# Sixteen-head causal attention on eight cores: products with V cut into pieces, and one of two causal selections moved to VectorE

## The chip, the cores and the metric

One Trainium2 chip, all 8 cores. Each core computes one of the eight sequences (512 tokens of 128 features) from beginning to end and exchanges nothing with the others. The metric is the device time of the slowest core, in microseconds.

## The reference, cut to what matters

Four stages follow one another, each of the form x = x + layernorm(stage(layernorm(x))): an attention by Fourier spectra, a mixture of eight experts, a causal attention, and a feed-forward layer whose weights are mixed by gates. The change touches only the third:

```
q = einsum('bse,hde->bshd', x, Wq) + bq        # S = 512, 16 heads of 8
k = ...; v = ...                               # the same with Wk, bk and Wv, bv
mask = triu(full((s, s), -inf), k=1)
scores = (einsum('bqhd,bkhd->bhqk', q, k) + mask) / sqrt(8)
attn = softmax(scores, axis=-1)
out = einsum('bhqk,bkhd->bqhd', attn, v)
```

## The kernel before, in words

A core holds the 512 tokens as four tiles of 128 rows. The attention works on four groups of four heads (G = 4, HG = 4; the code numbers them 0 to 3, so groups "two" and "three" of the title line of the change are g = 1 and g = 2, and the last is g = 3). For each group:

- Row maxima. TensorE makes query-by-key scores in bfloat16 into PSUM (`max_scores`, 11 banks a group), and VectorE takes their maxima (L1110, L1106). A small product turns the maxima of a group (`shift_turn`), ScalarE copies them (L466), and a DMA puts them into row 72 of Q (L293), so that the next product has the maximum already subtracted.
- Exponentials. `exp_scores(g, j)` fills bank j of ten with key-by-query scores: j = 0 to 3 are key tile 0 of the four heads (512 queries each), j = 4 to 7 hold key tiles 1 and 3 (384 and 128 queries), and j = 8, 9 hold key tile 2 of two heads (256 queries each). Each bank costs TensorE 512 columns. ScalarE takes two banks at a time (a pair) through Exp into `probs` in SBUF (L474): five pairs a group, 0 to 19 in all. Two or three pairs of banks are in use in turn: pair p from 15 on waits for the Exp of pair p-3, pair 14 for the last maximum.
- Causal selections. GpSimd sets the later keys of the diagonal 128x128 blocks of `probs` to zero with affine_select, in four parts a group (`drop_later_keys`, L385). Part 0 handles four blocks in one instruction, parts 1 to 3 handle two pairs of blocks in two instructions. The last part of a group needs its fifth pair, and covers key tile 2.
- Products with V. `weigh(g, key_tile)` multiplies the float32 `probs` with V for the four heads of the group. Each head writes 32 partitions of bank 6, with stationary blocks of 128x32. Key tiles 0, 1, 2 and 3 have 512, 384, 256 and 128 columns. Only bank 6 is used, so `weigh(g, 0)` waits for the copy of group g-1 out of it (`a_ot`).
- Outputs. VectorE copies bank 6 to SBUF (L1120; ScalarE for g = 0), TensorE turns the copy with four transposes into bank 7 (`turn_outputs`, L776), VectorE takes the reciprocal of the sums and multiplies (`divide`, L1089 and L1091). After g = 3 the layer norm follows at once.

TensorE's order is written out by hand. A loop over n = 0 to 49 issues `exp_scores` number n (n = 10 g + j, up to 39) and one bank of maxima, while there are any left, and behind them whatever a table puts at this n. The tables before are

```
WEIGH_AFTER = ((9, 0), (11, 1), (12, 3), (13, 2))    # last group: key tiles 0, 1, 3, 2 at n = 39, 41, 42, 43
WEIGH_TOGETHER = (13, 16, 13)                        # g = 0, 1, 2 whole, at n = 13, 26, 33
OUTPUTS_AFTER = 18                                   # turn_outputs(g) at n = 18, 28, 38, 48
```

All of TensorE's products are issued on L513 (a helper), so rows are told apart by their tiles: `probs,V` are the products with V, `Q,K` the scores for the exponentials, `k_in_group,q_in_place` and `causal,ident` those for the maxima, `ident,mx` the turn of the maxima.

Of the kernel before, what the change touches and what calls it, by code (L numbers as in the profile page):

```python
# [15 lines left out]
ALU = mybir.AluOpType  # L16
# [3 lines left out]
P = 128  # L20
# [13 lines left out]
G, HG = 4, 4  # L34
# [3 lines left out]
NEXP = 10  # L38
# [8 lines left out]
LATE_PAIR = 14  # L47
SHIFT_TURN = 2
SHIFT_AFTER = 2
WEIGH_AFTER = ((9, 0), (11, 1), (12, 3), (13, 2))  # L50
WEIGH_TOGETHER = (13, 16, 13)
OUTPUTS_AFTER = 18


MASKED_BY_DVE = 2
# [62 lines left out]
def build(nc, a, out):  # L118

    with ExitStack() as ctx:  # L120
        def sb(name, shape, dt=F32):
            return ctx.enter_context(nc.sbuf_tensor(name, shape, dt))

        def sem(name):
            return ctx.enter_context(nc.semaphore(name))

        def sems(names):
            return [sem(n) for n in names.split()]
# [19 lines left out]
        ident, ident16, minus16 = sb("ident", [P, P]), sb("ident16", [P, P], BF16), sb("minus16", [P, P], BF16)  # L148
        causal = sb("causal", [P, 4 * P], BF16)
        later = sb("later", [P, S], BF16)  # L150
        ones16 = sb("ones16", [H, S], BF16)
        idle = sb("idle", [P, S], BF16)
        minus_half, eps, dc = sb("minus_half", [P, T]), sb("eps", [P, T]), sb("dc", [1, 1])
# [50 lines left out]
        x_loaded, bqkv_loaded, swdT_loaded, late_loaded = sems("x_loaded bqkv_loaded swdT_loaded late_loaded")  # L204
        tw_loaded, x_stored = sems("tw_loaded x_stored")
        loaded = {p: sem(p + "_loaded") for p in PACKS}
        later_made = sem("later_made")
        ident_made, causal_made, ones16_made, v_made, idle_made = sems(
            "ident_made causal_made ones16_made v_made idle_made")
        dc_made, minus_made = sems("dc_made minus_made")  # L210
# [95 lines left out]
        @block.gpsimd  # L306
        def _(pool):
            step = Chain(pool, p_step)
            norms = [0]

            def power(o, source, tiles):
                nc.gpsimd.tensor_tensor(o[:, tiles], source[:, tiles], minus_half[:, tiles], ALU.pow).then_inc(n_rstd, 1)  # L312

            def rsqrt(after, with_eps, parts):

                for tiles in parts:
                    norms[0] += 1
                    pool.wait_ge(n_var, norms[0])
                    step.link(nc.gpsimd.tensor_tensor(with_eps[:, tiles], mv[:, after, tiles, 1], eps[:, tiles], ALU.add))  # L319
                    power(rstd[:, after], with_eps, tiles)  # L320

            def rsqrt_of_sum(parts):

                for tiles in parts:
                    norms[0] += 1
                    pool.wait_ge(n_var, norms[0])
                    power(rstd[:, 0], vx, tiles)

            def spread_of_x():

                pool.wait_ge(n_rstd, norms[0])
                nc.gpsimd.tensor_tensor(dev[:], vx[:], rstd[:, 0], ALU.mult)
                nc.gpsimd.tensor_tensor(vx1[:], vx[:], ones[:, 0:T], ALU.add).then_inc(n_spread, 1)

            def settle(xn_made):

                pool.wait_ge(xn_made, 2)
                for t in range(T):
                    last = nc.gpsimd.tensor_scalar(x[:, t, :], x[:, t, :], shift_of[:, t:t + 1], None, ALU.subtract)  # L339
                last.then_inc(n_settled, 1)  # L340


            nc.gpsimd.memset(minus_half[:], -0.5)
            step.link(nc.gpsimd.memset(eps[:], EPS))
            nc.gpsimd.memset(dc[:], float(S)).then_inc(dc_made, 1)
            nc.gpsimd.memset(zeros[:], 0.0)
            step.link(nc.gpsimd.memset(ones[:], 1.0))
            rsqrt(0, vx, HALVES)
            spread_of_x()
            nc.gpsimd.affine_select(out=ident[:], in_=ones[:], pattern=[[1, P]], base=0, channel_multiplier=-1,  # L350
                                    compare_op=ALU.is_equal, fill=0.0).then_inc(ident_made, 1)
            nc.gpsimd.affine_select(out=ident16[:], in_=ones[:], pattern=[[1, P]], base=0, channel_multiplier=-1,
                                    compare_op=ALU.is_equal, fill=0.0).then_inc(ident_made, 1)
            nc.gpsimd.affine_select(out=minus16[:], in_=zeros[:], pattern=[[1, P]], base=0, channel_multiplier=-1,
                                    compare_op=ALU.not_equal, fill=-1.0).then_inc(minus_made, 1)

            for j in range(4):
                nc.gpsimd.affine_select(out=causal[:, j * P:(j + 1) * P], in_=zeros[:], pattern=[[-1, P]], base=0,
                                        channel_multiplier=1, compare_op=ALU.is_ge, fill=-1e30).then_inc(causal_made, 1)
            nc.gpsimd.memset(later[:, 0:S - P], 0.0)  # L360
            nc.gpsimd.affine_select(out=later[:, S - P:S], in_=zeros[:], pattern=[[-1, P]], base=0,
                                    channel_multiplier=1, compare_op=ALU.is_ge, fill=-1e30).then_inc(later_made, 1)
            nc.gpsimd.memset(ones16[:], 1.0).then_inc(ones16_made, 1)
            step.link(nc.gpsimd.memset(V[:], 0.0))
            nc.gpsimd.memset(V[:, :, :, HD:HD + 1], 1.0).then_inc(v_made, 1)

            rsqrt(1, ve, HALVES)
            rsqrt_of_sum(HALVES)
            spread_of_x()
            settle(e_xn)  # L370
            for half in HALVES:
                rsqrt(1, ve, [half])
                rsqrt_of_sum([half])
            spread_of_x()

            def drop_later_keys(g, part):


                e = probs[:, g % 2]
                pool.wait_ge(a_ex, NEXP // 2 * g + part + 2)  # L380
                a, b, end = HG, HG + HG // 2, 2 * HG
                for diagonals in ((e[:, 0:HG, 0:P],), (e[:, a:b, 0:P], e[:, a:b, 3 * P:4 * P]),
                                  (e[:, b:end, 0:P], e[:, b:end, 3 * P:4 * P]),
                                  (e[:, end:NEXP, 0:P], e[:, end:NEXP, 2 * P:3 * P]))[part]:
                    last = nc.gpsimd.affine_select(out=diagonals, in_=diagonals, pattern=[[0, diagonals.shape[1]], [1, P]],  # L385
                                                   base=0, channel_multiplier=-1, compare_op=ALU.is_ge, fill=0.0)
                last.then_inc(a_sel, 1)

            pool.wait_ge(a_md, 1)
            settle(a_xn)  # L390
            for g in range(G):
                for part in range(4):
                    drop_later_keys(g, part)
            rsqrt(1, ve, HALVES)
            rsqrt_of_sum(HALVES)
            settle(f_xn)

            rsqrt(1, ve, LAST_PARTS)
# [112 lines left out]
        def _(pe):  # L511
# [243 lines left out]
            def weigh(g, key_tile):  # L755

                pe.wait_ge(a_sel, 4 * g + (1, 3, 4, 3)[key_tile])
                if key_tile == 0 and g:
                    pe.wait_ge(a_ot, g)
                n = S - key_tile * P  # L760
                for h in range(HG):
                    j, at = ((h, 0), (HG + h, 0), (2 * HG + h // 2, 2 * P * (h % 2)), (HG + h, 3 * P))[key_tile]
                    last = mm(ps[VW * h:VW * (h + 1), 6, key_tile * P:S], V[:, key_tile, HG * g + h, :],
                              probs[:, g % 2, j, at:at + n], start=key_tile == 0, stop=key_tile == 2)
                if key_tile == 2:
                    last.then_inc(a_av, 1)
# [27 lines left out]
            for n in range(G * NEXP + 10):  # L794
                if n < G * NEXP:
                    exp_scores(*divmod(n, NEXP))
                    next_maxima(1)
                if n == NMAX * (G - 1) - LEAD + 1:
                    shift_turn(G - 1)
                for lag, key_tile in WEIGH_AFTER:  # L800
                    if n - lag == NEXP * (G - 1):
                        weigh(G - 1, key_tile)
                for g, lag in enumerate(WEIGH_TOGETHER):
                    if n - lag == NEXP * g:
                        for _, key_tile in WEIGH_AFTER:
                            weigh(g, key_tile)
                g, j = divmod(n - OUTPUTS_AFTER, NEXP)
                if j == 0 and g >= 0:
                    turn_outputs(g)


            pe.wait_ge(loaded["p7"], 16)
# [48 lines left out]
        def _(dve):  # L861
            step = Chain(dve, d_step)
# [231 lines left out]
            for g in range(G):  # L1094
                for k in range(NMAX):
# [15 lines left out]
                            .then_inc(a_md, 1)  # L1111
                    if k == 6 and g > 2:
                        divide(g - 3)
            for g in range(1, G):

                dve.wait_ge(a_av, g + 1)
                if g >= 2:
                    dve.wait_ge(a_otr, g - 1)
                for queries in (slice(0, S),) if g < G - 1 else (slice(0, S // 2), slice(S // 2, S)):
                    nc.vector.tensor_copy(oT[:, g % 2, queries], ps[:, 6, queries]).then_inc(a_ot, 1)  # L1120
                divide(g)
# [134 lines left out]
```

## Time and profile before

| | us |
|---|---|
| median of 3 runs | 116.33 (115.7 to 118.1) |
| profiled execution, own time | 116.39 |
| span of its slowest core (0) | 114.3 |
| outside the span | 2.1 |
| spans of the eight cores | 111.4 to 114.3 |

Busy shares on core 0: TensorE 86%, VectorE 64%, ScalarE 43%, GpSimd 35%. A product's busy time is counted with its latency, so consecutive ones overlap, and a share of it isn't a share of the peak. Times in the rows are microseconds from the span's first instruction.

### The profile page before, as it was taken

The numbers are of one execution on the slowest core, as the hardware profiler recorded it, in microseconds if no ns is written. First come the engines' busy times: TensorE is split into PE (matmuls) and PEld (weight loads), VectorE is DVE, ScalarE is ACT, GpSimd is POOL, SyncE is SP. The second block draws the span as 40 slices with busy tenths as digits, with TensorE's granted clock in tenths as the row PEclk, the third lists the DMA queues.
The fourth block names the chain that finished last, engine by engine and source line by source line (L and its number), as shares of the span: only waits on it lengthen the run. The fifth ranks groups of instructions, "written<-read, shape, count | busy, mean of one in ns | idle before, by whom it ended". The sixth has DMA issues, their size and how long they took to land.

```text
span 114.3 us, 1964 instructions; the slowest of 8 cores (111.4 to 114.3 us)
## 1 busy us (share of the span) xinstructions
PE 98.1 (86%) x672; PEld 53.4 (47%) x672; DVE 72.9 (64%) x260; ACT 48.7 (43%) x72; POOL 39.6 (35%) x95
## 2 busy tenths in 40 slices
PE   5999989899998799788598999888988987899920
PEld 2457553447884375242263265344434333553920
DVE  0442459479897819999399748914122892499281
ACT  4000550256781157910197648746795004127200
POOL 2099418640005603500026305422452477100080
PEclk9999999999999999999999999999999999999996
DMA  2999999998100005536611601500000000000003
GB/s 50 171 294 334 285 354 351 344 318 302 42 0 6 0 3 137 139 89 140 159 32 52 159 0 34 176 1 6 0 0 0 6 0 0 0 0 0 0 0 92
DMA packets 4448, 11.65 MB, mean 102 GB/s; under 512 B 677, under 2 KB 2710, under 8 KB 4183
## 3 DMA queue, kind: packets, MB, share of 16 engines
q1 hardware_dynamic: 4437, 11.53, 34.2%
q8 instruction: 5, 0.08, 0.3%
q14 instruction: 4, 0.03, 0.1%
q10 hardware_dynamic: 2, 0.00, 0.0%
HBM read 10.45 MB, written 1.05 MB: 101 GB/s over the span
## 4 chain that ended last, share of the span: by engine, by line
PE 55%; DVE 19%; DMA 7%; issue 6%; ACT 4%; POOL 4%; SPq 2%; DVEq 0%; ACTq 0%
PE banks L513 51%; DMA K<-k_parts 5%; POOL rstd L312 3%; DVE st L866 2%; DMA q_parts<-qkp 2%; DVE u L1106 2%; ACT probs L474 2%; PE banks L776 2%; PE banks L616 2%; DVE u L1039 1%; PE banks L535 1%; DVE xn L881 1%; DVE prod L918 1%; DVE mv L872 1%; DVE x L909 1%
## 5 line engine op out<-in xcount | busy, mean ns | idle before, releaser
L474 ACT ACTIVATE probs<-banks 128x1024 f32<-128x1024 f32 x20 | 19.9, 1024 | 13.7 <-PE banks L513 13.7
L513 PE MATMUL banks<-idle 128*128 128x512 bf16 x76 | 22.3, 423 | 1.8 <-DVE idle L986 1.2
L385 POOL TENSOR_SCALAR_AFFINE_SELECT probs<-probs 128x256 f32<-128x256 f32 (+1 forms) x28 | 11.8, 442 | 27.6 <-ACT probs L474 27.3
L1110 DVE TENSOR_REDUCE mx<-banks 128x2 f32<-128x512 f32 (+3 forms) x28 | 16.3, 645 | 4.6 <-PE banks L513 4.4
L513 PE MATMUL banks<-k_in_group,q_in_place 128*128 128x256 bf16 (+3 forms) x64 | 16.2, 301 | 2.6 <-DVE mx L1110 1.3
L513 PE MATMUL banks<-Q,K 73*128 73x384 bf16 (+2 forms) x64 | 13.7, 300 | 1.5 <-DMA K<-k_parts 1.3
L513 PEld LDWEIGHTS banks<-idle 128*128 128x128 bf16 x76 | 7.2, 106 | 12.2 <-issue 3.4
L319 POOL TENSOR_TENSOR ve<-mv,eps 128x2 f32<-128x2 f32 (+1 forms) x9 | 1.8, 195 | 29.1 <-DVE mv L872 29.1
L513 PEld LDWEIGHTS banks<-k_in_group,q_in_place 128*128 128x128 bf16 x64 | 5.6, 96 | 11.0 <-DVE mx L1106 3.6
L513 PE MATMUL banks<-xT,p 128*128 128x256 f32 (+2 forms) x24 | 9.5, 512 | 1.2 <-ACT xT L494 0.8
L513 PE MATMUL banks<-probs,V 128*32 128x512 f32 (+3 forms) x128 | 9.8, 437 | 0.6 <-POOL probs L385 0.6
L339 POOL TENSOR_SCALAR x<-x,shift_of 128x128 f32<-128x128 f32 x12 | 7.3, 628 | 7.1 <-DVE mx L1110 5.1
L1106 DVE CUSTOM_DVE_ANT_0 u<-banks,later 128x384 bf16<-128x384 f32 (+1 forms) x16 | 9.2, 620 | 0.5 <-PE banks L513 0.5
L513 PEld LDWEIGHTS banks<-Q,K 73*128 73x128 bf16 x64 | 5.6, 98 | 5.9 <-DMA K<-k_parts 1.8
L513 PE MATMUL banks<-causal,ident 128*128 128x128 bf16 (+1 forms) x36 | 8.1, 236 | 0.0
L1120 DVE COPY p<-banks 128x512 f32<-128x512 f32 (+1 forms) x4 | 2.1, 555 | 8.3 <-PE banks L513 8.3
L1039 DVE SCALAR_TENSOR_TENSOR u<-banks,gate 128x704 bf16<-128x704 f32 x8 | 6.8, 886 | 0.5 <-PE banks L513 0.3
L434 ACT ACTIVATE hid<-banks 128x640 bf16<-128x640 bf16 (+1 forms) x8 | 5.8, 757 | 2.2 <-PE banks L616 2.1
L312 POOL TENSOR_TENSOR rstd<-vx,minus_half 128x2 f32<-128x2 f32 x8 | 5.7, 715 | 2.2 <-DVE vx L937 2.1
L312 POOL TENSOR_TENSOR rstd<-ve,minus_half 128x2 f32<-128x2 f32 (+1 forms) x9 | 6.2, 691 | 0.7
L1149 DVE SCALAR_TENSOR_TENSOR p<-TW2T,gates,p 128x256 f32<-128x256 f32 x16 | 6.4, 476 | 0.0
L513 PEld LDWEIGHTS banks<-probs,V 128*32 128x32 f32 x128 | 3.8, 109 | 5.5 <-issue 3.0
(139 smaller groups left out, 147.0 us busy)
## 6 DMA issues: line engine op xcount, KB each, us to landing
TW1T<-in_TW1T SPq DMA_DIRECT2D x1, 2048.0 KB, 17.9
TW2T<-in_TW2T SPq DMA_DIRECT2D x1, 2048.0 KB, 23.3
p<-in_p SPq DMA_DIRECT2D x2, 704.0 KB, 9.9
Q<-q_parts SPq DMA_DIRECT2D x4, 288.0 KB
K<-k_parts SPq DMA_DIRECT2D x12, 96.0 KB
p<-in_p SPq DMA_DIRECT2D x1, 731.5 KB, 12.9
p<-in_p SPq DMA_DIRECT2D x2, 256.0 KB, 6.0
p<-in_p SPq DMA_DIRECT2D x1, 416.0 KB, 7.0
```

What stands on the lines that cost most here:

```text
L312: nc.gpsimd.tensor_tensor(o[:, tiles], source[:, tiles], minus_half[:, tiles], ALU.pow).then_inc(n_rstd, 1)
L339: last = nc.gpsimd.tensor_scalar(x[:, t, :], x[:, t, :], shift_of[:, t:t + 1], None, ALU.subtract)
L385: last = nc.gpsimd.affine_select(out=diagonals, in_=diagonals, pattern=[[0, diagonals.shape[1]], [1, P]], base=0, channel_multiplier=-1, c ...
L434: nc.scalar.activation(hid[:, t % 2, first:end, :], ps[:, 4 + half, :].bitcast(BF16)[:, 0:(end - first) * P].rearrange("p (c s) -> p c s", ...
L474: nc.scalar.activation(probs[:, g % 2, 2 * j:2 * j + 2, :], ps[:, bank:bank + 2, :], ACT.Exp, scale=SCALE)\
L513: return nc.tensor.matmul(o, lhsT, rhs, start=start, stop=stop, **kw)
L616: last = nc.tensor.transpose(ps[:, 4 + half, :].bitcast(BF16)[:, (c - first) * P:(c - first + 1) * P], u[:, t % 2, c * P:(c + 1) * P], ide ...
L776: last = nc.tensor.transpose(ps[:, 7, t * P:(t + 1) * P], oT[:, g % 2, t * P:(t + 1) * P], ident[:])
L1039: nc.vector.scalar_tensor_tensor(out=o, in0=ps[:, 2 * half:2 * half + 2, 0:PAIR].rearrange("p k (e n) -> p k e n", e=2), scalar=0.0, in1=g ...
L1106: nc.vector.tensor_tensor_reduce(out=u[:, n % 2, 0:width], in0=ps[:, maxima_in(n), 0:width], in1=later[:, S - width:S], scale=1.0, scalar= ...
L1110: nc.vector.tensor_reduce(out=mx[:, first:first + heads, t], in_=scores, op=ALU.max, axis=AX_X)\
L1149: added = nc.vector.scalar_tensor_tensor(out=mW2[:, cols], in0=TW2T[:, expert, cols], scalar=gates[:, expert:expert + 1], in1=before[:, cols],
```

## The change

The two tables become one with a row for each group, all four groups take the key tiles in the order 0, 1, 3, 2, and the turns of the outputs get a place each. In loop numbers:

| | before | after |
|---|---|---|
| g = 0 | whole at 13, turn at 18 | the same |
| g = 1 | whole at 26, turn at 28 | tiles 0 and 1 at 27, tiles 3 and 2 at 29, turn at 32 |
| g = 2 | whole at 33, turn at 38 | tile 0 at 33, tile 1 at 35, tiles 3 and 2 at 39, turn at 40 |
| g = 3 | tiles 0, 1, 3, 2 at 39, 41, 42, 43, turn at 48 | the same |

Of one n, the groups come in rising order, so at n = 39 TensorE has `exp_scores` 39, tiles 3 and 2 of g = 2, then tile 0 of g = 3. In the last part of the last group GpSimd does one of its two selections, and VectorE the other, as a minimum with a matrix `kept` that holds 3e38 where the key is kept and 0 elsewhere; GpSimd makes that matrix at the start of the kernel.

```diff
-WEIGH_AFTER = ((9, 0), (11, 1), (12, 3), (13, 2))
-WEIGH_TOGETHER = (13, 16, 13)
-OUTPUTS_AFTER = 18
+WEIGH_AFTER = ({0: (13, 13, 13, 13), 1: (17, 17, 19, 19), 2: (13, 15, 19, 19), 3: (9, 11, 13, 12)})
+WEIGH_ORDER = (0, 1, 3, 2)
+OUTPUTS_AFTER = (18, 22, 20, 18)
...
+            big = nc.gpsimd.memset(kept[:], 3e38)
+            step.link(big)
+            nc.gpsimd.affine_select(out=kept[:], in_=kept[:], pattern=[[1, P]], base=0, channel_multiplier=-1,
+                                    compare_op=ALU.is_ge, fill=0.0).then_inc(keep_made, 1)
             nc.gpsimd.memset(ones16[:], 1.0).then_inc(ones16_made, 1)
...
-                                  (e[:, end:NEXP, 0:P], e[:, end:NEXP, 2 * P:3 * P]))[part]:
+                                  (e[:, end:NEXP, 0:P],) + ((e[:, end:NEXP, 2 * P:3 * P],) if g < G - 1 else ()))[part]:
...
                 pe.wait_ge(a_sel, 4 * g + (1, 3, 4, 3)[key_tile])
+                if g == G - 1 and key_tile == 2:
+                    pe.wait_ge(a_sel2, 1)
...
-                for lag, key_tile in WEIGH_AFTER:
-                    if n - lag == NEXP * (G - 1):
-                        weigh(G - 1, key_tile)
-                for g, lag in enumerate(WEIGH_TOGETHER):
-                    if n - lag == NEXP * g:
-                        for _, key_tile in WEIGH_AFTER:
+                for g in range(G):
+                    for key_tile in WEIGH_ORDER:
+                        if n - WEIGH_AFTER[g][key_tile] == NEXP * g:
                             weigh(g, key_tile)
-                g, j = divmod(n - OUTPUTS_AFTER, NEXP)
-                if j == 0 and g >= 0:
-                    turn_outputs(g)
+                for g in range(G):
+                    if n - OUTPUTS_AFTER[g] == NEXP * g:
+                        turn_outputs(g)
...
+            def drop_last_later_keys():
+
+                dve.wait_ge(keep_made, 1)
+                dve.wait_ge(a_ex, G * NEXP // 2)
+                diagonals = probs[:, (G - 1) % 2, 2 * HG:NEXP, 2 * P:3 * P]
+                nc.vector.tensor_tensor(diagonals, diagonals, kept[:].unsqueeze(1).to_broadcast([P, 2, P]), ALU.min)\
+                    .then_inc(a_sel2, 1)
+
             for g in range(1, G):
+                if g == G - 1:
+                    drop_last_later_keys()
 
                 dve.wait_ge(a_av, g + 1)
```

On VectorE the last turn of this loop is thus: the minimum, the wait for the last product with V, the copy out of bank 6, `divide(3)`; the turn before it ends with `divide(2)`.

## Rows read from the trace of the kernel before

**Rows 1.** The chain that ended last, core 0, from 74 to 92: start, length, what.
```profile
77.48 0.70 DVE p L1120
...
82.83 1.95 ACT probs L474 x2
...
84.84 0.78 POOL probs L385 x2
...
85.66 1.60 PE banks L513 x24
...
87.28 0.44 DVE p L1120
```

**Rows 2.** ScalarE's timeline, 74 to 88: start, length, instruction, idle time before it.
```profile
75.28 0.27 ACT L466 ACTIVATE shp<-banks 16x128 bf16<-16x128 f32 x1
77.75 1.02 ACT L474 ACTIVATE probs<-banks 128x1024 f32<-128x1024 f32 x1 [2.21 <-PE banks L513]
79.14 2.85 ACT L474 ACTIVATE probs<-banks 128x1024 f32<-128x1024 f32 x3 [0.36 <-PE banks L513]
82.83 2.85 ACT L474 ACTIVATE probs<-banks 128x1024 f32<-128x1024 f32 x3 [0.84 <-PE banks L513]
```

**Rows 3.** TensorE's timeline, core 0, 74.8 to 87.3, from several narrow windows.
```profile
74.85 0.28 PE L513 MATMUL banks<-ident,mx 128*16 128x128 f32 x1 [0.39 <-DVE mx L1106]
...
74.97 2.42 PE L513 MATMUL banks<-probs,V 128*32 128x512 f32 x30
...
77.32 0.61 PE L513 MATMUL banks<-Q,K 73*128 73x384 bf16 x4
...
78.23 0.66 PE L776 MATMUL banks<-ident,p 128*128 128x128 f32 x4 [0.29 <-DVE p L1120]
78.72 1.25 PE L513 MATMUL banks<-Q,K 73*128 73x256 bf16 x6
...
79.89 2.36 PE L513 MATMUL banks<-probs,V 128*32 128x512 f32 x32
...
82.19 1.26 PE L513 MATMUL banks<-Q,K 73*128 73x384 bf16 x10
83.29 0.60 PE L776 MATMUL banks<-ident,p 128*128 128x128 f32 x4
...
83.73 0.38 PE L513 MATMUL banks<-Q,K 73*128 73x256 bf16 x2
84.04 1.07 PE L513 MATMUL banks<-probs,V 128*32 128x512 f32 x8
...
85.66 1.55 PE L513 MATMUL banks<-probs,V 128*32 128x384 f32 x24 [0.56 <-POOL probs L385]
```

**Rows 4.** TensorE's weight loads inside the product of group g = 2.
```profile
80.78 0.13 PEld L513 LDWEIGHTS banks<-probs,V 128*32 128x32 f32 x4 [0.30 <-issue]
...
81.42 0.35 PEld L513 LDWEIGHTS banks<-probs,V 128*32 128x32 f32 x12 [0.19 <-issue]
```

**Rows 5.** VectorE's timeline, core 0, 73 to 90: the division of group g = 2.
```profile
83.93 0.26 DVE L1089 RECIPROCAL orec<-banks 128x16 f32<-128x16 f32 x1 [0.92 <-PE banks L776]
84.22 0.29 DVE L1091 TENSOR_TENSOR p<-banks,orec 128x128 f32<-128x128 f32 x1
```

**Rows 6.** The page's costliest groups: busy, mean ns, idle before.
```profile
L1149 DVE SCALAR_TENSOR_TENSOR p<-TW2T,gates,p 128x256 f32<-128x256 f32 x16 | 6.4, 476 | 0.0
```

**Rows 7.** DMA issues from 70 to 90: count, size, us to landing.
```profile
Q<-shp SPq DMA_DIRECT2D x1, 4.0 KB, 1.7
```

**Rows 8.** GpSimd's timeline near the start, core 0.
```profile
16.68 0.20 POOL L319 TENSOR_TENSOR ve<-mv,eps 128x2 f32<-128x2 f32 x1 [4.00 <-DVE mv L872]
```

**Rows 9.** Windows of core 3: stretch, length, busy of each engine, then TensorE's clock.
```profile
95.00:96.00 1.00, 0.78 (x7) 0.49 (x5) 0.00 (x0) 0.46 (x2) 0.25 (x1) 1.00 0.00 0
97.00:98.00 1.00, 1.00 (x8) 0.27 (x4) 0.96 (x5) 0.00 (x0) 0.00 (x0) 0.50 0.00 0
98.00:100.00 2.00, 2.00 (x12) 0.27 (x4) 2.00 (x7) 0.00 (x0) 0.00 (x0) 0.50 0.00 0
```

More of the change, by code:

```diff
@@ L150, in build @@
         later = sb("later", [P, S], BF16)
+        kept = sb("kept", [P, P])
         ones16 = sb("ones16", [H, S], BF16)
@@ L206, in build @@
         loaded = {p: sem(p + "_loaded") for p in PACKS}
-        later_made = sem("later_made")
+        later_made, keep_made, a_sel2 = sems("later_made keep_made a_sel2")
         ident_made, causal_made, ones16_made, v_made, idle_made = sems(
```

## The prediction

> **What bounds the kernel now.** I read the chain of waits first, over the stretch that the change touches. It runs from TensorE through the last exponentials, a pair of selections and the last 24 passes of the products with V to the copy that opens the tail [rows 1]. Everything behind that copy depends on it with no slack, and the change leaves it alone, so the question is when this product ends: 87.21 before (85.66 + 1.55) [rows 3]. Next ScalarE's timeline: before 77.75, 79.14 and 82.83 it sat idle for 2.21, 0.36 and 0.84 us, always for TensorE [rows 2]. These 3.4 us look like what there is to gain. Last, TensorE's own timeline over the same 12 us [rows 3], which decides. It hardly rests: a whole product with V holds it from 74.97 to 77.32 and another from 79.89 to 82.19. The visible rests are 0.29 us at 78.23, where it waits for VectorE's copy, and 0.56 us at 85.66, where it waits for GpSimd. So ScalarE waits because TensorE is full, and better order can return at most these 0.85 us unless it also removes work, which it doesn't. Each join of a product with V to other work costs something too, and the change makes more joins.
>
> **Unit prices**, all from [rows 3, 4]. One bank of scores: five between 82.19 and 83.29, so 0.22 us. Four transposes: 83.29 to 83.73, 0.44. Inside a product with V, key tile 0 takes 80.78 - 79.89 = 0.89, alone about 0.87; tile 1 takes 81.42 - 80.78 = 0.64; tiles 3 and 2 together have the same 384 columns, so 0.64, of which tile 2 has two thirds, 0.43. **Entry** into a product: the bank of scores of 83.73 and what follows take 0.31 to 84.04, so 0.31 - 0.22 = 0.1. **Exit**: 79.89 + 0.89 + 0.64 + 0.64 = 82.06, next work at 82.19, so 0.13; by the product of 74.97, 77.32 - 77.14 = 0.18; I take 0.15. The end of the last one to be seen by others: 85.66 + 2 x 0.64 = 86.94, end 87.21, so 0.27; by the one of 79.89 (end 82.25) 0.19; I take 0.22. One more piece thus costs 0.25 us of TensorE.
>
> The Trainium skill (TensorEngine Tiling (Array Packing), Key Properties) says that changing the tiling mode, here from the 128-column scores to the 32-column V blocks, drains TensorE; the same skill (TensorE: Matmul & The Clock Gate, Single matmul latency) gives a warm constant of 166 ns for one matmul. As an estimate from these, two drains a piece make 0.33 instead of my 0.25, and three pieces 0.24 us more than my sum, which would give 117.6. It speaks against the change, and the gaps of 0.1 and 0.15 in [rows 3] agree in kind and are smaller.
>
> **The change step by step, as times on core 0's own clock.** Until 74.97 nothing is altered: the turn of maxima still waits for VectorE [rows 3].
>
> *Group g = 1.* Bank 27 now goes first, 74.97 to 75.19, so its pair of exponentials starts when ScalarE is free of its small copy, at 75.55 (75.28 + 0.27) [rows 2] instead of 77.75: 2.2 us earlier. Tiles 0 and 1: 75.29 to 76.80 (1.51), out at 76.95. Banks 28, 29 to 77.39. Tiles 3 and 2: 77.49 to 78.13, seen as ended at 78.35. VectorE's copy (0.70 [rows 1]) ends at about 79.07. Banks 30 to 32: 78.28 to 78.94; bank 30 needs the DMA of the shift, which lands 1.7 us after an issue at about 75.6 [rows 7], 77.3, in time. The turn of the outputs now stands behind bank 32 and waits until 79.11: 0.17 us, where it was 0.29. Turn to 79.55, bank 33 to 79.77.
>
> *Group g = 2.* Tile 0 from 79.87 to 80.74, out 80.89; banks 34, 35 to 81.33; tile 1 from 81.43 to 82.07, out 82.22; banks 36 to 39 to 83.10. That is 0.84 us before the place that bank 39 leaves now (83.94), and ScalarE's last Exp ends near 84.8 instead of 85.68. Up to here the change works. Then tiles 3 and 2: 83.20 to 83.84, seen at 84.06.
>
> *The new stall.* Behind them in TensorE's queue stands tile 0 of g = 3, which needs bank 6 free. The only copy out of it starts now: 84.08 to 84.78. TensorE rests from 83.84 to 84.82. Before, this copy ran beside banks 34 to 38 and cost nothing. Queued behind the waiting product are the turn of g = 2 and all the rest, and there are no scores left to put in between. Tile 0 runs 84.82 to 85.69, out 85.84; turn to 86.28, tile 1 of g = 3 from 86.38 to 87.02, tile 3 to 87.24. The selections that they need are done (the last needed pair ends near 83.9, plus 0.78 for two selections [rows 1]), so the 0.56 us wait for GpSimd is gone.
>
> *VectorE's minimum.* No row has this operation. It is in VectorE's queue behind the division of g = 2, which waits for the turn. The division starts 0.20 after the turn ends (83.93 against 83.73) and both its instructions take 0.58 (83.93 to 84.51) [rows 3, 5]: 86.48 to 87.06. The nearest row for the minimum is a two-operand operation of the same 128x256 float32: 0.40 apart (6.4 / 16), 0.476 from start to end [rows 6]. A bound from below is the 0.29 of half the size [rows 5]. I take 0.45: 87.08 to 87.53. Tile 2 of g = 3 then starts at 87.56 instead of 87.24, 0.3 us of wait. The selection taken off GpSimd, half of 0.78, saves nothing: both selections would have ended near 85.7.
>
> *End:* 87.56 + 0.43 + 0.22 = 88.21 against 87.21, **+1.0 us**. As a check by gaps: three more pieces cost 0.75; the stall takes 0.98 where entry and exit of a normal join (0.25, already in the count of pieces before) stood, so 0.73; the minimum 0.3; returned are 0.56 and about 0.12 of waits; the sum is 1.1. After that, the copies, turn, division and norms follow as before.
>
> *At the start* GpSimd gets a memset and a selection of 128x128. Their price is below the 0.78 us of two selections twice as wide [rows 1]; they move the block of set-up work, and GpSimd is idle 4.00 us before it is next awaited at 16.68 [rows 8]. SP's DMA of the ones waits behind them by as much, but SP's next one is due only in the attention, 30 us later. If that cover were gone it would cost up to 0.8 us. Booked at 0. VectorE's new wait for the 20th Exp (84.8) ends long before its turn comes; behind it stands only the last copy, which needs tile 2 anyway.
>
> **Sum.** 116.39 (profiled execution, 114.3 of span and 2.1 around) + 1.0 = 117.4; that execution stands 0.06 above the median, so the forecast for a median is 117.4 as well, under 1% slower. Bounds: joins at next to nothing, as between tiles inside one product (-0.75), and a minimum of 0.29 (-0.15), give +0.1; exits of 0.2 and entries of 0.12 and a longer minimum give +1.3. About 2% (2.3 us) is what a measurement of this kernel can tell from no change.
>
> **Rivals.**
> *ScalarE was the bound.* If filling its idle 3.4 us is what counts, because joins are cheap and the copy hides, then the end follows the last Exp, which comes 0.85 us earlier: 115.5. For it: every wait of ScalarE's is for TensorE, and the chain passes through two of its exponentials [rows 1, 2]. Against it: the copy of 0.70 us out of the only bank cannot hide, as no work stands between. The Trainium skill (SBUF — State Buffer, SBUF: two separate sides) adds that a VectorE operation with two SBUF inputs and a GpSimd one that reads SBUF exclude each other for a whole instruction; in this rival the minimum and the last selection would start together, and one would wait about 0.4 us for the other, giving 115.9. In my forecast they are apart by over a microsecond.
> *The clock falls: the other side.* Core 3 shows a fall: TensorE was busy 0.78 us of the microsecond from 95, and from 97 to 100 it ran at 0.50 of its clock, 1.2 instead of 2.4 GHz [rows 9]. Three microseconds at half clock lose up to 1.5. The change puts a new rest of 1.0 us and one of 0.3 within four microseconds at 83.8 to 87.6, ahead of norms with further rests. If that triggers it on the slowest core, the time is 117.4 + 1.5 = 118.9, over 2% slower. It decides from the point where the stall at 84 or the rests behind it bring one core that was at full clock to half. Against: core 0 has kept 1.00 through rests of 0.56.
> *The pieces cancel out.* Earlier exponentials, joins and the shifted copy meet at 87.2 within 0.2 us: 116.4. It would need joins that cost nothing, the stall remaining.
>
> **How the numbers follow.** Forecast 0.77; ScalarE as bound 0.10; cancelling out 0.08; clock 0.05. The range runs from 116.0 to 118.3: from the cancelling case less 0.4, to the upper bound of 117.7 plus 0.6, as the single runs before stood 0.6 below to 1.8 above their median. It leaves out the case of ScalarE as bound and that of the clock. Faster by over 2%: 0.02; slower by over 2%: 0.06, the clock case and a little more; within 2%: 0.92.
>
> **What the profile after should show.** The pair after ScalarE's small copy starts at once instead of 2.2 us later. TensorE's rest of 0.29 shrinks to under 0.2. A rest of 0.8 to 1.0 us released by the copy L1120 stands before tile 0 of the last group, and one of about 0.3 released by the minimum before the last pass. The last Exp ends some 0.9 us earlier than before, and the last product with V ends 1.0 later, counted from the last turn of maxima. I am wrong if the last product follows at once after the selections, if no rest stands at the copy, or if TensorE's joins are free.

## The result, and the profile after

The changed kernel takes 117.58 us (median of 4 runs, 117.16 to 117.66) against 116.02 for the kernel before in the same comparison (115.46 to 118.1). The ratio is 1.014, 95% interval 1.009 to 1.019: slower, by less than 2%. The forecast was 117.4 in a range of 116.0 to 118.3. The ratios here and below leave out executions in which one die as a whole was longer at a lower granted clock.

The profiles show the change in one stretch. I measure it from the start of the last turn of maxima on TensorE to the start of the first copy of the last group on VectorE. Before, that is 87.28 - 74.85 = 12.43 [rows 1, 3]; after, on its slowest core (6), 88.42 - 74.60 = 13.82. Every one of the eight cores gives 12.43 or 12.44 before and 13.81 or 13.82 after. From that copy to the end of the span seven of the eight cores take 27.0 to 27.1 in both kernels. So the change cost **1.38 us** there, where the forecast had 1.0. The two medians are 1.56 apart; the other 0.18 is within the spread of single executions.

TensorE's timeline of the changed kernel, core 6 (L518 is L513 of before and L783 is L776):

```profile
74.60 0.39 PE L518 MATMUL banks<-ident,mx 128*16 128x128 f32 x2 [0.39 <-DVE mx L1110]
74.92 0.39 PE L518 MATMUL banks<-Q,K 73*128 73x384 bf16 x2
...
75.25 1.71 PE L518 MATMUL banks<-probs,V 128*32 128x512 f32 x16
...
76.89 0.61 PE L518 MATMUL banks<-Q,K 73*128 73x256 bf16 x4
77.43 0.86 PE L518 MATMUL banks<-probs,V 128*32 128x128 f32 x16
...
78.22 0.82 PE L518 MATMUL banks<-Q,K 73*128 73x512 bf16 x3
...
79.10 0.66 PE L783 MATMUL banks<-ident,p 128*128 128x128 f32 x4
79.59 0.38 PE L518 MATMUL banks<-Q,K 73*128 73x512 bf16 x1
...
79.91 1.06 PE L518 MATMUL banks<-probs,V 128*32 128x512 f32 x8
...
80.90 0.61 PE L518 MATMUL banks<-Q,K 73*128 73x384 bf16 x4
...
81.44 0.85 PE L518 MATMUL banks<-probs,V 128*32 128x384 f32 x8
...
82.23 1.05 PE L518 MATMUL banks<-Q,K 73*128 73x384 bf16 x8
...
83.21 0.86 PE L518 MATMUL banks<-probs,V 128*32 128x128 f32 x16
...
84.97 1.06 PE L518 MATMUL banks<-probs,V 128*32 128x512 f32 x8 [0.91 <-DVE p L1134]
85.97 0.65 PE L783 MATMUL banks<-ident,p 128*128 128x128 f32 x4
...
86.55 1.81 PE L518 MATMUL banks<-probs,V 128*32 128x384 f32 x24
```

Where before two whole products stand, five pieces now stand between scores. A new rest of 0.91 before 84.97 is released by the copy, and the 0.56 of [rows 3] that GpSimd released is gone. The last line hides one more rest: 24 passes took 1.55 before and 1.81 here. The chain splits it:

```profile
84.83 0.14 issue
...
86.62 1.00 PE banks L518 x16
87.62 0.10 issue
87.72 0.67 PE banks L518 x8
```

The last eight passes are key tile 2. VectorE's timeline over the same time, to be set against [rows 5], says what they waited for: the minimum, L1123, which starts as soon as the division is through and ends at 87.57.

```profile
84.13 0.69 DVE L1134 COPY p<-banks 128x512 f32<-128x512 f32 x1 [3.75 <-PE banks L518]
86.66 0.26 DVE L1093 RECIPROCAL orec<-banks 128x16 f32<-128x16 f32 x1 [1.83 <-PE banks L783]
86.95 0.29 DVE L1095 TENSOR_TENSOR p<-banks,orec 128x128 f32<-128x128 f32 x1
87.16 0.41 DVE L1123 TENSOR_TENSOR probs<-probs,kept 128x256 f32<-128x256 f32 x1
88.42 0.76 DVE L1134 COPY p<-banks 128x256 f32<-128x256 f32 x2 [0.84 <-PE banks L518]
```

ScalarE, against [rows 2]:

```profile
75.35 1.02 ACT L479 ACTIVATE probs<-banks 128x1024 f32<-128x1024 f32 x1
77.54 1.02 ACT L479 ACTIVATE probs<-banks 128x1024 f32<-128x1024 f32 x1 [1.16 <-PE banks L518]
78.86 2.17 ACT L479 ACTIVATE probs<-banks 128x1024 f32<-128x1024 f32 x2 [0.30 <-PE banks L518]
81.55 1.02 ACT L479 ACTIVATE probs<-banks 128x1024 f32<-128x1024 f32 x1 [0.52 <-PE banks L518]
82.88 1.94 ACT L479 ACTIVATE probs<-banks 128x1024 f32<-128x1024 f32 x2 [0.30 <-PE banks L518]
```

The 2.21 us wait is gone, and from the last turn of maxima the last Exp ends 82.88 + 1.94 - 74.60 = 10.22 later, where it was 82.83 + 2.85 - 74.85 = 10.83: 0.61 earlier, where some 0.9 was forecast. Nobody uses that time. This is what the change bought, and it is off the path.

The set-up work on GpSimd stayed covered, as [rows 8] let expect. The matrix costs some 0.5 us from 9.72 to 10.23, and 3.84 us of idle time still stand before the next call:

```profile
9.72 0.20 POOL L364 MEMSET kept<- 128x128 f32 x1
9.99 0.29 POOL L366 TENSOR_SCALAR_AFFINE_SELECT kept<-kept 128x128 f32<-128x128 f32 x1
...
16.59 0.20 POOL L320 TENSOR_TENSOR ve<-mv,eps 128x2 f32<-128x2 f32 x1 [3.84 <-DVE mv L876]
```

### The profile page after: what moved, and what is told of

Same layout as the page of the kernel before. It is cut to its first block, busy times and chain, and to the rows that moved or that the text cites. A ratio compares the mean times of both kernels' runs of the same rounds, so it can differ in the third digit from the quotient of the medians.

```text
span 115.4 us, 1962 instructions; the slowest of 8 cores (112.4 to 115.4 us)
## 1 busy us (share of the span) xinstructions
PE 98.7 (85%) x666; PEld 52.6 (46%) x672; DVE 73.0 (63%) x261; ACT 48.9 (42%) x72; POOL 39.6 (34%) x96
## 4 chain that ended last, share of the span: by engine, by line
PE 57%; DVE 20%; DMA 7%; issue 7%; POOL 3%; ACT 3%; SPq 2%; DVEq 0%; ACTq 0%
PE banks L518 52%; DMA K<-k_parts 5%; POOL rstd L313 3%; DVE st L870 2%; PE banks L783 2%; DMA q_parts<-qkp 2%; DVE u L1110 2%; PE banks L621 2%; DVE p L1134 2%; DVE u L1043 1%; PE banks L540 1%; DVE xn L885 1%; DVE prod L922 1%; DVE mv L876 1%; DVE x L913 1%
## 5 line engine op out<-in xcount | busy, mean ns | idle before, releaser
L518 PE MATMUL banks<-idle 128*128 128x512 bf16 x73 | 21.7, 425 | 1.9 <-DVE idle L990 1.2
L518 PE MATMUL banks<-k_in_group,q_in_place 128*128 128x256 bf16 (+3 forms) x63 | 15.8, 300 | 2.6 <-DVE mx L1114 1.3
L518 PE MATMUL banks<-Q,K 73*128 73x384 bf16 (+2 forms) x64 | 14.0, 300 | 1.5 <-DMA K<-k_parts 1.2
L518 PEld LDWEIGHTS banks<-idle 128*128 128x128 bf16 x76 | 7.2, 105 | 12.2 <-issue 3.6
L518 PE MATMUL banks<-probs,V 128*32 128x512 f32 (+3 forms) x128 | 10.5, 439 | 1.0 <-DVE p L1134 0.9
L518 PEld LDWEIGHTS banks<-k_in_group,q_in_place 128*128 128x128 bf16 x64 | 5.6, 96 | 11.0 <-DVE mx L1110 3.8
L518 PE MATMUL banks<-xT,p 128*128 128x256 f32 (+2 forms) x24 | 9.5, 512 | 1.2 <-ACT xT L499 0.8
L518 PEld LDWEIGHTS banks<-Q,K 73*128 73x128 bf16 x64 | 5.4, 98 | 7.4 <-issue 3.5
L518 PE MATMUL banks<-causal,ident 128*128 128x128 bf16 (+1 forms) x34 | 7.3, 228 | 0.3 <-DVE mx L1114 0.3
L518 PEld LDWEIGHTS banks<-xT,p 128*128 128x128 f32 (+1 forms) x24 | 3.8, 183 | 5.2 <-issue 2.4
```

The lines of the kernel that those rows point to most:

```text
L518: return nc.tensor.matmul(o, lhsT, rhs, start=start, stop=stop, **kw)
```

## The experiments

All are rows of the same tables. "Stretch" is the one defined above. Since it repeats to 0.01 us on most kernels and the time of a run does not (the last turn of maxima starts anywhere from 71.1 to 76.4 on the clocks of the profiled cores), the stretch carries the verdicts and the ratio is given beside it. A dash stands where a kernel had only one or two executions.

| kernel | g = 1 at, turn | g = 2 at, turn | minimum | stretch, us | ratio to before |
|---|---|---|---|---|---|
| before | 26, 28 | 33, 38 | no | 12.43 | |
| after | 27 27 29 29, 32 | 33 35 39 39, 40 | yes | 13.82 | 1.014 (1.009 to 1.019) |
| e1 | as before | as before | yes | 12.44 | 1.007 (1.001 to 1.013) |
| e2 | as after | as after | no | 13.52 | 1.014 (1.006 to 1.022) |
| e3 | as after | as before | no | 12.70 | 1.002 (0.993 to 1.011) |
| e4 | as before | as after | no | 13.26 | 1.011 (1.003 to 1.020) |
| e5 | 27, 32 | as before | no | 12.17 to 12.47 | - |
| e6 | 26, 32 | as before | no | 12.35 | 1.006 (1.001 to 1.012) |
| e7 | 26, 32 | 33 33 35 35, 38 | no | 12.35 | 0.993 (0.988 to 0.998) |
| e8 | as after | 33 35 37 37, 40 | no | 13.08 | - |
| e9 | 27, 32 | 33 33 35 35, 39 | no | 11.94 to 12.13 | 0.991 (0.985 to 0.997) |
| e10 | as e9 | as e9 | yes | 12.18 (two cores 12.24, 12.49) | - |

(Places in the order of key tiles 0, 1, 3, 2; one number where the group stands whole.)

The ratio carries something besides the stretch. In every profile a core with a granted clock of 0.985 takes some 28.7 us from the copy to the end instead of 27.0 to 27.1; in the kernel before and the changed one this is a fall to half clock in the norms behind the attention (below, under "The clock"). e6 and e7 have nearly the same stretch on every core, yet their ratios are 1.006 and 0.993: a core at such a clock is the slowest in five of the eight executions that count for e6, and in two of seven for e7. So a ratio within 1% of 1 says little about the change by itself.

**e1: the minimum alone.**

```diff
-WEIGH_AFTER = ({0: (13, 13, 13, 13), 1: (17, 17, 19, 19), 2: (13, 15, 19, 19), 3: (9, 11, 13, 12)})
-OUTPUTS_AFTER = (18, 22, 20, 18)
+WEIGH_AFTER = ({0: (13, 13, 13, 13), 1: (16, 16, 16, 16), 2: (13, 13, 13, 13), 3: (9, 11, 13, 12)})
+OUTPUTS_AFTER = (18, 18, 18, 18)
```

> The kernel before in its order of products, with only the minimum on VectorE (and its matrix made by GpSimd at the start). Measure: the stretch from the start of the last turn of maxima on TensorE to the start of the last group's first copy out of bank 6 on VectorE, 12.43 us before and 13.82 after, on all eight cores to 0.01. Theory (the minimum costs only where it queues behind the division of the group before): here that division is done a microsecond before the last Exp, the minimum and the halved selection end by 86.2 on the clock of before, and TensorE reaches key tile 2 only at 86.5, so the stretch stays 12.43 within 0.05 and the time within 0.1 us. Rival (the last selection bound the end and its split saves half of 0.78): 12.1. Rival (the two exclude each other on the port that VectorE and GpSimd share): minimum and selection one behind the other, up to 0.1 longer, 12.5.

12.44 on seven cores (one has 12.53): the split neither costs nor gains there. The ratio leans above 1 although the stretch is unchanged. In all seven executions that count for e1 the slowest core has a granted clock of 0.983 to 0.985, against four of seven for the kernel before; whether the change has a part in that is open. GpSimd and VectorE on core 3 of e1:

```profile
84.88 0.41 POOL L390 TENSOR_SCALAR_AFFINE_SELECT probs<-probs 128x256 f32<-128x256 f32 x1 [0.15 <-ACT probs L479]
84.92 0.65 DVE L1123 TENSOR_TENSOR probs<-probs,kept 128x256 f32<-128x256 f32 x1 [1.28 <-ACT probs L479]
```

Side by side the minimum takes 0.65, against 0.41 alone in the changed kernel, and ends 0.28 after the selection. By the Trainium skill (SBUF — State Buffer, SBUF: two separate sides) a VectorE operation with two SBUF inputs and a GpSimd one that reads SBUF use a shared port, and one fully blocks the other. The trace agrees that the minimum is held up, by 0.24 us; a whole 0.41 from the selection's end would have put its end at 85.70, and it came at 85.57. The half taken from GpSimd comes back as a longer minimum: the pair ends at 85.57, some 0.1 us before two selections in a row (0.78) would.

**e2: the pieces alone.** The changed kernel with `e[:, end:NEXP, 2 * P:3 * P]` back on GpSimd for all groups, and no minimum.

```diff
-                if g == G - 1 and key_tile == 2:
-                    pe.wait_ge(a_sel2, 1)
...
-                if g == G - 1:
-                    drop_last_later_keys()
```

> The changed kernel with both selections of the last part on GpSimd, so only the order of the products is changed. Same stretch, 12.43 before and 13.82 after. Theory: key tile 2 of the last group no longer waits for a minimum that stands behind the division of the group before, and TensorE goes through: the rest of 0.10 and the late release go, tile 2 starts 0.85 after tile 1 starts instead of 1.17, so 13.50. Rival (the minimum costs nothing, all of the loss is in the joins and the copy): 13.8.

13.52 on six cores, 13.53 on two. The minimum is worth 0.29 to 0.30 us, all of it as a wait. TensorE of e2, core 1: the rest at the copy stays, and the last 24 passes are whole again at 1.50.

```profile
84.75 1.06 PE L518 MATMUL banks<-probs,V 128*32 128x512 f32 x8 [0.91 <-DVE p L1130]
...
86.33 1.50 PE L518 MATMUL banks<-probs,V 128*32 128x384 f32 x24
```

**e3 and e4: one group each** (both without the minimum).

```diff
 # e3
+WEIGH_AFTER = ({0: (13, 13, 13, 13), 1: (17, 17, 19, 19), 2: (13, 13, 13, 13), 3: (9, 11, 13, 12)})
+OUTPUTS_AFTER = (18, 22, 18, 18)
 # e4
+WEIGH_AFTER = ({0: (13, 13, 13, 13), 1: (16, 16, 16, 16), 2: (13, 15, 19, 19), 3: (9, 11, 13, 12)})
+OUTPUTS_AFTER = (18, 18, 20, 18)
```

> Only group g = 1 in pieces (tiles 0 and 1 at 27, tiles 3 and 2 at 29, turn at 32), g = 2 whole at 33 and its turn at 38 as before, both selections on GpSimd. Same stretch, 12.43 before. Theory (pieces cost 0.25 each, 0.2 more for scores right behind the turn of maxima, returned 0.15 to 0.2 at the turn of the outputs; no rest at the copy of g = 2): the group g = 2 starts 0.27 later than before and all behind it with it, 12.70. Rival (ScalarE as the bound, which here starts its pair 2.2 us earlier): under 12.2.

> Only group g = 2 in pieces (33, 35, 39, 39, turn at 40), g = 1 whole at 26 and its turn at 28 as before, both selections on GpSimd. Same stretch, 12.43 before. Theory (two pieces at 0.25, a rest of 0.9 for the copy before tile 0 of the last group, 0.56 of wait for GpSimd returned): 0.27 less than the pieces-only kernel, 13.23, and a rest of 0.9 released by the copy. Rival (the loss sits in the pieces of both groups evenly, 1.1 over three pieces): g = 2 has two of the three, 13.1 without such a rest. If e3 and e4 add up to e2 within 0.05, the two groups are independent.

12.70 and 13.26, so +0.27 and +0.83, which add up to e2's +1.09 within 0.01: the two groups are independent, and three quarters of the pieces' loss is in g = 2, the group whose last piece stands right before the last group. In e3 ScalarE's pair starts 2.2 us earlier and the kernel is no faster; this is the plainest evidence against ScalarE's waits as what there is to gain.

**e5: scores right behind the turn of maxima.**

```diff
+WEIGH_AFTER = ({0: (13, 13, 13, 13), 1: (17, 17, 17, 17), 2: (13, 13, 13, 13), 3: (9, 11, 13, 12)})
+OUTPUTS_AFTER = (18, 22, 18, 18)
```

> Group g = 1 whole, but at 27 instead of 26, so that a bank of scores stands right behind the last turn of maxima, and its outputs turned at 32; g = 2 and 3 as before, selections on GpSimd. The stretch (start of the last turn of maxima to the start of the last group's first copy) is 12.43 before. No piece is added. Theory (scores behind the turn of maxima cost 0.2 more than a product with V behind it; the later turn of outputs returns about 0.3 and has no rest): 12.3, with 0.32 from the turn of maxima to bank 27. Rival (the 0.2 belongs to the pieces): 0.12 there and 12.1.

Nothing is in pieces here, and the price is there all the same, on core 2:

```profile
73.52 0.39 PE L518 MATMUL banks<-ident,mx 128*16 128x128 f32 x2 [0.39 <-DVE mx L1108]
73.84 0.39 PE L518 MATMUL banks<-Q,K 73*128 73x384 bf16 x2
...
74.16 2.36 PE L518 MATMUL banks<-probs,V 128*32 128x512 f32 x32
```

0.32 from the turn of maxima to the scores, as in the changed kernel (74.60 to 74.92), against 0.12 to a product with V before (74.85 to 74.97 [rows 3]). The stretch is 12.17 on three cores, lower than the 12.3 expected, and up to 12.47 on the others. On core 1 the seven score passes behind the product take 1.51 instead of 1.26 us, a rest of 0.25. No releaser is printed for it, but bank 30 is among them and needs the DMA of the shift, and the time from that DMA's issue to its landing goes with the stretch core by core: 2.4 to 2.5 us on the three cores with 12.17, then 2.6, 2.7, 2.8, 2.8 and 2.9 on those with 12.24, 12.30, 12.37, 12.42 and 12.47. The same holds for e9 (2.3 to 2.5 at 11.94, 2.7 to 2.8 at 12.06 to 12.13) and for the one core of e1 with 12.53 (3.4). That it is the cause was not tried by an edit.

**e6: only the turn of outputs of g = 1 later, at 32.**

```diff
-WEIGH_TOGETHER = (13, 16, 13)
-OUTPUTS_AFTER = 18
+WEIGH_AFTER = ({0: (13, 13, 13, 13), 1: (16, 16, 16, 16), 2: (13, 13, 13, 13), 3: (9, 11, 13, 12)})
+OUTPUTS_AFTER = (18, 22, 18, 18)
```

> The kernel before with one edit: the outputs of g = 1 are turned at 32 instead of 28, so VectorE's copy runs beside five banks of scores instead of two. Stretch 12.43 before. Theory (TensorE bounds this stretch, so a rest taken away from it returns in full): the rest of 0.29 goes and the chain from 79.89 on comes earlier by it, 12.15. Rival (GpSimd's selection and ScalarE's exponentials bound the end, and the wait for GpSimd of 0.56 grows by as much): 12.43. Rival (ScalarE, whose pair 14 now starts earlier, is what counts): under 12.0.

12.35, a miss: 0.08 came back, not 0.28. TensorE now has bank 32 before the turn of the outputs, and reaches it before the Exp that frees it is done, since the whole product at 26 still holds up that pair. ScalarE and TensorE, core 2:

```profile
74.65 3.77 ACT L479 ACTIVATE probs<-banks 128x1024 f32<-128x1024 f32 x4 [2.21 <-PE banks L518]
75.72 0.39 PE L518 MATMUL banks<-Q,K 73*128 73x512 bf16 x1 [0.18 <-ACT probs L479]
```

**e7: e6, and g = 2 in two halves, at 33 and 35.**

```diff
-WEIGH_AFTER = ({0: (13, 13, 13, 13), 1: (16, 16, 16, 16), 2: (13, 13, 13, 13), 3: (9, 11, 13, 12)})
+WEIGH_AFTER = ({0: (13, 13, 13, 13), 1: (16, 16, 16, 16), 2: (13, 13, 15, 15), 3: (9, 11, 13, 12)})
```

> As e6, and g = 2 in two pieces without moving it behind the scores: tiles 0 and 1 at 33, tiles 3 and 2 at 35. Stretch 12.43 before. Theory (the piece costs 0.25 but stands before a copy that still has banks 36 to 38 beside it, and it brings the last pairs of exponentials forward, which takes away the wait of 0.56 for GpSimd): 11.9. Rival (a piece costs 0.25 and returns nothing): 12.4. This should be the shortest stretch of all kernels so far, and a time some 0.5 us under that of before.

12.35, the second miss; neither theory's number. The wait for GpSimd before key tile 1 is gone, as expected, but another has come up before key tile 2. What was returned went into the piece (0.25) and into a rest before the turn of g = 2, for which three banks are too short. Core 2:

```profile
81.10 0.83 PE L518 MATMUL banks<-Q,K 73*128 73x384 bf16 x6
...
81.98 0.66 PE L781 MATMUL banks<-ident,p 128*128 128x128 f32 x4
...
82.79 2.66 PE L518 MATMUL banks<-probs,V 128*32 128x512 f32 x32
```

Three banks from 81.10 are 0.66, so TensorE could turn at 81.76 and did at 81.98. The 32 passes of the last line take 2.66, where a product without a wait takes 2.36 (e5, at 74.16): 0.3 of rest is merged into them. The chain of core 2, and of the other seven cores alike, shows whose it is:

```profile
82.90 1.03 ACT probs L479
...
83.99 0.78 POOL probs L390 x2
...
84.81 0.68 PE banks L518 x8
```

The last eight passes, key tile 2, wait for the last two selections. So here ScalarE's last exponential and GpSimd bound the end, and this is the place where a split of these two selections could pay: the division of g = 2 is through at 83.26, before that exponential ends at 83.93. No run tries the minimum there.

**e8: the last piece of g = 2 two banks earlier**, in the kernel of e2.

```diff
-... 2: (13, 15, 19, 19), ...
+... 2: (13, 15, 17, 17), ...
```

> The pieces-only kernel (13.52) with tiles 3 and 2 of g = 2 at 37 instead of 39, so that banks 38 and 39 stand between the end of g = 2 and tile 0 of the last group, which still waits for the copy. Theory (from the last column of g = 2 to tile 0 it is the copy's 1.1 us, whatever stands between; the two banks now fit into it): 0.44 less, 13.08, and a rest of about 0.3 in place of 0.9. Rival (the additional join costs its 0.25 in full): 13.3. Rival (the rest was not the cost): 13.5.

13.08: 0.44 less than e2, two banks' worth, to the hundredth. Core 0:

```profile
82.67 0.61 PE L518 MATMUL banks<-Q,K 73*128 73x256 bf16 x4
83.64 1.07 PE L518 MATMUL banks<-probs,V 128*32 128x512 f32 x8 [0.36 <-DVE p L1130]
```

The rest shrinks from 0.91 to 0.36 and the join between is free, since it falls into the copy's time. The rest was the cost.

**e9 and e10: a version for both, and the minimum in it.**

```diff
+WEIGH_AFTER = ({0: (13, 13, 13, 13), 1: (17, 17, 17, 17), 2: (13, 13, 15, 15), 3: (9, 11, 13, 12)})
+OUTPUTS_AFTER = (18, 22, 19, 18)
```

> Group g = 1 whole at 27, its turn at 32; g = 2 in two pieces, tiles 0 and 1 at 33, tiles 3 and 2 at 35, its turn at 39 behind tile 0 of the last group instead of 38; both selections on GpSimd. Stretch 12.43 before, 12.17 on the undisturbed cores with g = 1 at 27 alone, 12.35 with the halves and a whole g = 1 at 26. Theory (TensorE's gaps add up): g = 2 starts 0.18 earlier than in the kernel with the halves, where bank 32 waited for a late Exp, and the rest of 0.22 before the turn of g = 2 now has tile 0 of the last group in it: 11.95 to 12.0 on cores where the DMA of the shift doesn't hold up bank 30, up to 0.3 more on those where it does. Rival (the last exponentials and selections bound the end as soon as TensorE's rests are gone): 12.2 or more everywhere, with a rest released by GpSimd.

> The joined kernel with the minimum on VectorE as in the change. Theory (the minimum stands behind the division of g = 2, whose turn now comes after tile 0 of the last group): the division ends about 11.3 after the last turn of maxima starts and the minimum at 11.75, where TensorE could start key tile 2 at about 11.5, so 0.15 to 0.3 longer than the joined kernel. Rival (with TensorE's rests gone the last selection on GpSimd is late, and the split returns up to 0.4): shorter than the joined kernel.

e9 has 11.94 on five cores and 12.06 to 12.13 on three, 0.49 under before on the five, and 1.88 under the changed kernel. Its ratio of 0.991 (0.985 to 0.997) points the same way, within 2%. Core 0: product, turn and product stand one behind the other with no rest printed, and GpSimd's last selections end at 84.47, just when key tile 2 is due (83.62 + 0.85).

```profile
82.04 1.06 PE L518 MATMUL banks<-probs,V 128*32 128x512 f32 x8
...
83.04 0.66 PE L781 MATMUL banks<-ident,p 128*128 128x128 f32 x4
83.62 1.55 PE L518 MATMUL banks<-probs,V 128*32 128x384 f32 x24
...
83.71 0.76 POOL L390 TENSOR_SCALAR_AFFINE_SELECT probs<-probs 128x256 f32<-128x256 f32 x2
```

e10 has 12.18, 0.24 longer. On its core 2 the 24 passes are 1.81 again, waiting for a minimum queued behind the division:

```profile
84.56 1.81 PE L518 MATMUL banks<-probs,V 128*32 128x384 f32 x24
...
85.17 0.42 DVE L1123 TENSOR_TENSOR probs<-probs,kept 128x256 f32<-128x256 f32 x1
```

## Why the prediction held, point by point, and where its sizes were off

- **TensorE bounds the stretch; ScalarE's waits are a symptom.** Shown, by e3: the pair started 2.2 us earlier and the end came 0.27 later. e6 and e7 add limits: once TensorE's own rests go, ScalarE's late pair is next, and then the last two selections on GpSimd.
- **The cap of 0.85.** The prediction read it from the printed rests, 0.29 and 0.56. These begin at the modelled end of the last product, some 0.2 us after the next could have started. From start to start they are 78.23 - (77.32 + 0.44) = 0.47 and 85.66 - (84.04 + 0.87) = 0.75, so 1.22 in all. Its "0.17 us, where it was 0.29" therefore sets two measures side by side; on one measure the rest at the turn of outputs went from 0.47 to 79.10 - (78.22 + 0.66) = 0.22, a little over the 0.2 forecast.
- **Group g = 1.** Forecast: g = 2 starts at 79.87, 0.02 earlier than before. Measured: 79.91 - 74.60 = 5.31 behind the last turn of maxima, against 5.04 before, so 0.27 later, and e3 gives the same 0.27. The mis-sized term is the start: bank 27 behind the turn of maxima was taken at 0.12, the price of a product with V there, and costs 0.32 (changed kernel and e5). The other 0.09 is half in the copy, which by the chain starts 0.93 behind its piece (77.43 to 78.36) against 0.88 in the sum, and half in the turn of outputs, 79.10 to 79.59 = 0.49 against 0.44.
- **Joins.** One piece more was booked at 0.25. Entry 76.89 to 77.43 less two banks is 0.10; exit is 0.12 to 0.15 (77.43 + 0.64 = 78.07 to 78.22 is 0.15; 79.91 + 0.87 to 80.90 is 0.12). The sum of 0.25 was right. The 0.33 a piece that the prediction worked out beside its sum isn't borne out, and that its 117.6 is the measured time is chance.
- **The stall at the copy.** Forecast: from the start of the last piece of g = 2 to tile 0 of the last group 1.62 (83.20 to 84.82). Measured 1.76 (83.21 to 84.97). The copy itself is 0.69; it starts 0.04 later than booked, and the release behind it took 0.14 instead of 0.04. Shown to be the cost by e8, and e4 puts g = 2 at 0.83 in all, where the forecast's steps without the minimum come to 0.70.
- **The minimum behind the division.** Forecast 0.3 us; measured 0.29 to 0.30 (e2). Two errors cancel in it: the operation took 0.41, not 0.45, and the release 0.15, not 0.03. Off that queue it costs nothing (e1).
- **GpSimd's wait of 0.56** did go, and **the set-up** stayed covered.
- **The clock.** The rival needed the new rests to bring down TensorE's clock. The profiles show no sign of it: two cores show the fall, core 3 before [rows 9] and core 1 after, in the same place, the norms behind the attention. Windows of core 1 of the changed kernel:

```profile
94.00:96.00 2.00, 1.31 (x6) 0.49 (x4) 0.00 (x0) 1.40 (x5) 1.75 (x4) 1.00 0.00 0
...
98.00:100.00 2.00, 2.00 (x16) 0.44 (x8) 2.00 (x6) 0.00 (x0) 0.00 (x0) 0.50 0.00 0
```

  From the copy to the end these two cores take 28.66 us against 27.0 to 27.1 on the other fourteen, so the fall costs 1.6 us, near the 1.5 of the rival; one core of eight in either profile has it. By the granted clock of 0.983 to 0.986, 5 of the 32 cores in the four executions of the changed kernel have it, and 40 of 184 in the 23 of the kernel before that were taken beside e5 to e8.

In sum: 0.27 + 0.83 + 0.29 = 1.39 by the experiments against -0.02 + 0.70 + 0.32 = 1.0 of the forecast. The mechanism held, and half of the missing 0.4 is one term, the switch from the turn of maxima to scores. That the forecast time is off by only 0.2 us is partly luck: it started from one execution of 116.39, and the kernel before has a median of 116.02 in the comparison, so 0.37 too much at the base made up for a change booked too small.

## What to carry to other kernels

When an engine waits often, look first at whether the one it waits for has any rest; if it has none, an order that feeds the waiter sooner only moves waits about. Before cutting a product into pieces, count each join on the full engine, and keep the last piece away from the next user of its only PSUM bank by at least the copy's time. A helper operation given to another engine is only as early as the operation queued ahead of it there.

## What the runs showed of the hardware that was not expected

The same step of TensorE costs differently by its neighbour: a product with V (stationary 128x32) starts 0.12 us after the start of the turn of maxima (128x16), scores (128x128) 0.32 after it, in e5 and the changed kernel alike. The turn is two passes, and before, the second of them starts together with the product with V (74.97 in [rows 3]), while scores start only some 0.2 behind it.

```profile
74.97 0.27 PE L513 MATMUL banks<-ident,mx 128*16 128x128 f32 x1
```

After a rest, a product with V starts 0.14 to 0.15 us after VectorE's operation has ended (84.83 to 84.97, 87.57 to 87.72), where transposes start 0.05 after one; behind GpSimd it was 0.04 (85.62 to 85.66 [rows 1, 3]). No run here tells why.
